# A relational graph layer on one core: a new order for the first twenty microseconds

## The chip, the cores and the metric

The kernel runs on one core of a Trainium2 chip. The metric is the device time of one execution in microseconds (us). A core has five engines that run their own instruction rows and meet only at semaphores: TensorE (PE, matrix products), VectorE (DVE), ScalarE (ACT), GpSimd (POOL) and SyncE (SP, which here only issues transfers). VectorE, ScalarE and GpSimd compute element by element. An engine that waits holds up everything behind it in its own row.

## The reference

```python
x = x + gnn(_layernorm(x), ...)      # x: 1250 x 1024, 20000 edges of 8 types
x = x + ffn(_layernorm(x), ...)
def _rgcn(x, edge_index, edge_type, weight, root, bias):
    msgs = x[src]
    out = x @ root + bias
    for r in range(weight.shape[0]):                       # 8 relations
        mask = (edge_type == r).astype(x.dtype)
        sums = segment_sum(msgs * mask[:, None], dst)
        cnt = segment_sum(mask, dst)
        out = out + sums / maximum(cnt, 1.0)[:, None] @ weight[r]
    return out
z = concatenate([u, x], axis=1) @ w_gate + b_gate          # u = _rgcn(...)
h = tanh(u) * z + x * (1.0 - z)
```

The second step is a layer of 1024 x 1024 with weights rounded to three values. Everything is float32.

## The kernel before

The 1250 nodes are ten tiles of 128 rows (the last has 98), numbered by `t` or `m`. The 1024 x 1024 matrices are cut into halves of 512 columns; one half is a "unit" (`u`, written as loop `n` and step `s`), and unit 0 is the first. A unit's weights are eight parts `k` of 128 x 512. For each tile and part TensorE makes three products of 512 columns (`products`): upper x by upper w, upper x by lower w, lower x by upper w, so that two values of reduced precision together carry a float32. A tile of a unit is 24 products into one of two banks `yb`; ScalarE copies the bank out (`take`) and SyncE stores it. Ten tiles make a unit, and twenty-two units follow one another, later ones with the gathered messages of the edges in between.

Unit 0 is special, since x is not there yet. For each node tile the work is:

- SyncE loads it (`load_x`) into `XA[t]` (tiles `agg`, `gath`, `extra`).
- VectorE makes its statistics (`statistics`: two halves and one combination), then for a group of tiles (`LN_GROUPS`) `roots`: it adds epsilon, ScalarE takes the square root (`sqrt_group`), VectorE makes the reciprocal and normalises each tile of the group in place (`normalise`).
- TensorE transposes it in eight pieces into the two banks `tb` (`transpose_tile`), at the places that `TRANSPOSE_AT` gives: `(m, k): t` means behind part `k` of tile `m`. Tile 0 is transposed ahead of everything.
- ScalarE copies each bank to `xt_hi`, the upper part (`tr_half`), and VectorE subtracts that from the bank to get `xt_lo`, the lower part (`split_x`). TensorE's first product of a tile waits for both of its `xt_lo` halves (`tr_lo`).

The weights of unit 0 are loaded to eight places (`first_stage`). ScalarE copies them to `w_hi` (`first_hi`), and GpSimd subtracts to get `w_lo`, one behind the other. Parts 6 and 7 are loaded only when the first two parts' places are free again. The weights of unit 1 are split during unit 0 in the same way, one part for each tile from `m` = 1 on.

The identity for the transposes is built by GpSimd, ahead of its `w_lo`. The order of each engine's row is written by hand, so what stands behind a wait is decided by the code.

Of the kernel before, what the change touches and what calls it, by code (L numbers as in the profile page):

```python
# [27 lines left out]
P = 128  # L28
# [4 lines left out]
KT = D // P  # L33
# [15 lines left out]
def nr(t):  # L49

    return min(TP, N - t * TP)


def build(nc, x, src, dst, etype, wall, bias, bgate, wffn, gamma, beta, out):
    ctx = ExitStack()
    with ctx:
# [66 lines left out]

        s_const = sem("s_const")
        s_x = [sem(f"s_x{t}") for t in range(NT)]
        s_dve = sem("s_dve")
# [211 lines left out]
        def _(sp):  # L338
# [6 lines left out]
            def load_first(k):  # L345

                if k >= 6:
                    sp.wait_ge(w_lo_done, k - 5)
                sp.dma_start(first_stage[k], wall[k * P:(k + 1) * P, :]).then_inc(w_first[k], 16)

            for t in range(2):
                load_x(t)
                load_first(t)
            for k in range(2, 6):
                load_first(k)
            load_x(2)
            load_first(6)
            load_x(3)
            load_first(7)
            for t in range(4, NT):  # L360
                load_x(t)

            for n, (first, iters, units, _, half) in enumerate(LOOPS):
# [86 lines left out]
        def _(pe):  # L450
# [18 lines left out]
            def ranks():  # L469

                w2 = 2 * EC
                pe.wait_ge(s_const, 7)
# [35 lines left out]

            pe.wait_ge(s_const, 5)
            for n, (first, iters, units, pairs, half) in enumerate(LOOPS):  # L510
                with loop(pe, iters) as i:
                    for s in range(units):
                        for m in range(NT):
                            u = i * units + (first + s)
                            if n == 0 and s == 0:
                                if m == 0:
                                    pe.wait_ge(xl_ready, 1)
                                    transpose_tile(XA[0], 0, 0)
                                pe.wait_ge(tr_lo, 2 * (m + 1))
                            todo = [(i * (2 * sum(pairs)) + (2 * before(n) + c + half * CH), c % 2,  # L520
# [104 lines left out]
        def _(act):  # L625
# [30 lines left out]
            act.sem_inc(y_free, 2)  # L656
            for k in range(3):
                first_hi(k)
            sqrt_group(0)
            for k in range(3, 6):  # L660
                first_hi(k)
            for h in range(2):
                tr_half(h, 0, h)
            for k in range(6, KT):
                first_hi(k)

            for n, (first, iters, units, pairs, half) in enumerate(LOOPS):
                with loop(act, iters) as i:
                    for s in range(units):
                        u = i * units + (first + s)  # L670
                        for m in range(NT):
                            if n == 0 and s == 0:
                                for k in range(KT):
                                    if (m, k) in TRANSPOSE_AT:
                                        t = TRANSPOSE_AT[m, k]
                                        for h in range(2):
                                            tr_half(2 * t + h, t, h)
                                if m in (0, 3):
                                    sqrt_group(1 if m == 0 else 2)
                            def next_weights():  # L680
# [25 lines left out]
                            if (n, s) != (4, 1) and not late(n, s * NT + m):  # L706
                                if n == 0 and s == 0 and m == 0:
                                    act.wait_ge(w_lo_done, 4)
# [77 lines left out]
        def _(dve):  # L786
            steps = [0]

            def done(ins):
# [3 lines left out]
                dve.wait_ge(s_dve, steps[0])  # L793

            dve.sem_inc(agg_added, MB)
            done(dve.memset(mv[:, NT - 1, :], 0.0))

            def row_stats(tile, mean_var, n):
# [26 lines left out]

            for t in range(2):
                statistics(t)
            roots(0)
            for t in range(2):
                split_x(t)  # L830
            for t in range(2, 5):
                statistics(t)
            roots(1)
            split_x(2)
            statistics(5)
            statistics(6)
            split_x(3)
            statistics(7)
            statistics(8)
            split_x(4)  # L840
            statistics(9)
            roots(2)
            for t in range(5, NT):
# [337 lines left out]
        @block.gpsimd  # L1181
        def _(pool):
            pool.iota(iota[:, :], pattern=[[1, CH]], base=0, channel_multiplier=0,
                      allow_small_or_imprecise_dtypes=True).then_inc(s_const, 1)
            pool.memset(idx_all[:, :, :], 0).then_inc(s_const, 1)
            for m in (ident, ident_b):
                pool.memset(m[:, :], 1.0).then_inc(s_const, 1)
            pool.wait_ge(s_const, 4)
            pool.affine_select(out=ident[:, :], in_=ident[:, :], compare_op=ALU.is_equal, fill=0.0, base=0,
                               pattern=[[-1, P]], channel_multiplier=1)  # L1190
            pool.affine_select(out=ident_b[:, :], in_=ident_b[:, :], compare_op=ALU.is_equal, fill=0.0, base=0,
# [7 lines left out]

            for k in range(KT):  # L1200
                pool.wait_ge(w_hi_done, k + 1)
                pool.tensor_tensor(w_lo[:, 0, k, :], first_stage[k], f(w_hi[:, 0, k, :]), ALU.subtract).then_inc(w_lo_done, 1)

            def triangles():
# [3 lines left out]
                pool.memset(low_tri, 1.0).then_inc(s_const, 1)  # L1208
                pool.wait_ge(s_const, 6)
                pool.affine_select(out=low_tri, in_=low_tri, compare_op=ALU.is_gt, fill=0.0, base=0,  # L1210
# [136 lines left out]
```

## Time and profile before

| | |
|---|---|
| median of 3 runs | 1562.66 us (1561.8 to 1564.09) |
| the profiled execution's own time | 1563.04 us |
| its span, first to last instruction | 1561.3 us |
| TensorE busy | 1502.3 us, 96% of the span |
| VectorE, GpSimd, ScalarE busy | 991.2, 754.8, 559.4 us |
| first unit's first product | 15.72 us after the start |

The engine that is busy nearly all the time is TensorE, and the page's chain of work that ended last goes through it for 85% of the span. A busy product in the trace is longer (0.39 us) than the step from one product to the next (0.23 us), since products overlap; the steps between starts tell the pace.

### The profile page before, as it was taken

How to read it: one execution, taken by the hardware profiler on the slowest of the kernel's cores; microseconds unless marked ns; L12 is line 12 of the kernel's file. 1: busy time of each engine (PE TensorE's matmuls, PEld its weight loads, DVE VectorE, ACT ScalarE, POOL GpSimd, SP SyncE). 2: the span in 40 equal slices, each digit the busy share in tenths (PEclk: the TensorE clock that was granted, in tenths of full speed). 3: DMA queues.
4: the chain of work that ended last, by engine and by line, in shares of the span. 5: the costliest groups of instructions: out<-in, count | busy, mean ns of one | idle time of the engine just before them, and what ended most of it. 6: DMA issues, size and time to landing. Idle time of an engine off the chain costs nothing.

```text
span 1561.3 us, 21842 instructions
## 1 busy us (share of the span) xinstructions
PE 1502.3 (96%) x6780; PEld 1181.7 (76%) x6780; DVE 991.2 (63%) x1776; ACT 559.4 (36%) x907; POOL 754.8 (48%) x677
## 2 busy tenths in 40 slices
PE   6999999999999999999999999999979999978978
PEld 5877877777777778787787877878757878757854
DVE  6466904984885365555345556538868888556886
ACT  3311222111111233433233433325534555436652
POOL 3223312222322577777547777626646656066630
PEclk9999999999999999999999999999999999988989
DMA  6343532222212555555545655657786777653313
GB/s 219 108 154 105 171 115 91 82 67 72 82 65 80 155 168 177 162 181 159 157 139 162 177 162 164 173 178 239 227 207 166 220 229 225 193 177 122 116 64 132
DMA packets 106102, 235.78 MB, mean 151 GB/s; under 512 B 20525, under 2 KB 22180, under 8 KB 105994
## 3 DMA queue, kind: packets, MB, share of 16 engines
q0 software_dynamic: 38368, 107.06, 25.0%
q1 hardware_dynamic: 67626, 127.41, 23.9%
q8 instruction: 52, 0.85, 0.2%
q14 instruction: 56, 0.46, 0.1%
HBM read 173.32 MB, written 63.64 MB: 152 GB/s over the span
## 4 chain that ended last, share of the span: by engine, by line
PE 85%; DVE 4%; DMA 4%; issue 3%; POOL 2%; ACT 1%; DVEq 0%; SPq 0%; POOLq 0%; ACTq 0%
PE yb L505 23%; PE yb L507 22%; PE yb L506 22%; PE ab L486 3%; PE ab L487 2%; PE perm_b L496 2%; PE yb L619 1%; DMA w_stage<-in_weights 1%; PE cnt_b L486 1%; PE perm_b L486 1%; PE cnt_b L487 1%; PE perm_b L487 1%; PE ab L619 1%; DMA gath<-y_dram,idx_all 1%; DMA agg<-in_ffn_weight 1%
## 5 line engine op out<-in xcount | busy, mean ns | idle before, releaser
L505 PE MATMUL yb<-w_hi,xt_hi 128*128 128x512 f32 (+1 forms) x1680 | 668.7, 398 | 2.2 <-DVE xt_lo L333 2.2
L507 PE MATMUL yb<-w_hi,xt_lo 128*128 128x512 f32 (+1 forms) x1680 | 663.2, 395 | 0.0
L506 PE MATMUL yb<-w_lo,xt_hi 128*128 128x512 f32 (+1 forms) x1680 | 662.3, 394 | 0.0
L505 PEld LDWEIGHTS yb<-w_hi,xt_hi 128*128 128x128 f32 (+1 forms) x1680 | 313.3, 186 | 78.2 <-DVE xt_lo L333 3.4
L507 PEld LDWEIGHTS yb<-w_hi,xt_lo 128*128 128x128 f32 (+1 forms) x1680 | 312.7, 186 | 77.6
L506 PEld LDWEIGHTS yb<-w_lo,xt_hi 128*128 128x128 f32 (+1 forms) x1680 | 313.2, 186 | 75.2
L649 ACT ACTIVATE evict<-yb 128x512 f32<-128x512 f32 (+1 forms) x190 | 113.2, 596 | 691.0 <-PE yb L507 691.0
L1233 POOL DMA_INDIRECT gath<-y_dram,idx_all x264 | 263.5, 998 | 146.2 <-DVE msg_lo L993 65.7
L1197 POOL TENSOR_TENSOR w_lo<-w_stage,w_hi 128x512 fp32r<-128x512 f32 x64 | 106.8, 1668 | 322.4 <-ACT w_hi L633 308.2
L1230 POOL DMA_INDIRECT w_slot<-inv_dram,idx_all x176 | 177.0, 1006 | 92.5 <-issue 40.5
L993 DVE SCALAR_TENSOR_TENSOR msg_lo<-gath,w_slot,msg_hi 128x512 fp32r<-128x512 f32 x132 | 99.2, 751 | 142.1 <-ACT msg_hi L701 141.1
L701 ACT ACTIVATE msg_hi<-gath,idx_all 128x512 fp32r<-128x512 f32 x132 | 95.4, 724 | 104.6 <-PE ab L487 65.0
L993 DVE SCALAR_TENSOR_TENSOR msg_lo<-gath,idx_all,msg_hi 128x512 fp32r<-128x512 f32 x132 | 99.4, 753 | 44.0 <-ACT msg_hi L701 43.6
L991 DVE TENSOR_SCALAR onehot<-iota,low_s 128x128 fp32r<-128x128 f32 x352 | 101.9, 289 | 22.1 <-PE ab L487 11.9
L633 ACT ACTIVATE w_hi<-w_stage 128x512 fp32r<-128x512 f32 x168 | 104.3, 622 | 10.4 <-DMA w_stage<-in_weights 10.3
L1233 POOL DMA_INDIRECT extra<-y_dram,idx_all x88 | 87.1, 990 | 40.1 <-issue 19.7
L956 DVE TENSOR_TENSOR agg<-iota,extra 125x880 f16<-125x880 f32 x32 | 35.3, 1104 | 100.7 <-DVEq L942 55.8
L701 ACT ACTIVATE msg_hi<-gath,w_slot 128x512 fp32r<-128x512 f32 x132 | 89.0, 716 | 22.5 <-PE ab L487 15.7
L486 PE MATMUL ab<-msg_hi,onehot 128*128 128x512 f32 x176 | 70.0, 398 | 10.0 <-DVE msg_lo L993 10.0
L487 PE MATMUL ab<-msg_lo,onehot 128*128 128x512 f32 x176 | 69.6, 395 | 0.0
L1052 DVE TENSOR_TENSOR w_lo<-w_stage,w_hi 128x512 fp32r<-128x512 f32 x64 | 43.9, 686 | 33.5 <-ACT w_hi L633 33.3
L1003 DVE TENSOR_TENSOR agg<-agg,ab 128x512 f32 x88 | 60.4, 686 | 7.0 <-issue 3.5
(245 smaller groups left out, 1590.2 us busy)
## 6 DMA issues: line engine op xcount, KB each, us to landing
w_stage<-in_weights SPq DMA_DIRECT2D x174, 256.0 KB, 3.6
y_dram<-evict SPq DMA_DIRECT2D x144, 256.0 KB
agg<-in_ffn_weight POOLq DMA_DIRECT2D x16, 512.0 KB, 4.4
rz_dram<-evict SPq DMA_DIRECT2D x27, 256.0 KB
agg<-in_x SPq DMA_DIRECT2D x9, 512.0 KB, 5.0
agg<-rz_dram SPq DMA_DIRECT2D x9, 512.0 KB, 3.4
gath<-y_dram,idx_all POOLq DMA_INDIRECT x264, 3.9
gath<-in_x SPq DMA_DIRECT2D x8, 512.0 KB, 5.1
```

The source lines that it names most:

```text
L486: pe.matmul(mb[b][0:TP, :], onehot[:, e, 0:TP], msg_hi[:, e, :], start=e == 0, stop=False)
L487: pe.matmul(mb[b][0:TP, :], onehot[:, e, 0:TP], msg_lo[:, e, :], start=False, stop=e == 1).then_inc(agg_mm, 1)
L505: pe.matmul(o, xh, w_hi[:, s, k, :], start=k == 0, stop=False)
L506: pe.matmul(o, xh, w_lo[:, s, k, :], start=False, stop=False)
L507: return pe.matmul(o, xl, w_hi[:, s, k, :], start=False, stop=k == KT - 1)
L633: act.activation(w_hi[:, s, k, :], w_stage[:, k % STG, :], ACT.Copy).then_inc(w_hi_done, 1)
L649: act.activation(evict[0:n, b, :], yb[b][0:n, :], ACT.Copy).then_inc(y_free, 1)
L701: act.activation(msg_hi[:, e, :], gslot[s6], ACT.Copy, scale=scale).then_inc(msg_hi_done, 1)
L993: dve.scalar_tensor_tensor(msg_lo[:, e, :], gslot[s6], factor, f(msg_hi[:, e, :]), ALU.mult, ALU.subtract).then_inc(msg_lo_done, 1)
L1197: pool.tensor_tensor(w_lo[:, s, k, :], w_stage[:, k % STG, :], f(w_hi[:, s, k, :]), ALU.subtract).then_inc(w_lo_done, 1)
L1230: pool.indirect_dma_start(out=w_slot[:, s8, :], out_offset=None, in_=inv_dram, in_offset=bass.IndirectOffsetOnAxis(ap=idx_all[:, 1, c:c + ...
L1233: pool.indirect_dma_start(out=gslot[s8], out_offset=None, in_=y_dram[half], in_offset=bass.IndirectOffsetOnAxis(ap=idx_all[:, 0, c:c + 1], ...
```

## The change

Five things, all in the first stretch of the program.

1. The identity is built by VectorE (a running sum of ones, a transposition of 32 x 32 blocks, and four comparisons), with a semaphore `ident_set` of its own. GpSimd builds only `ident_b`, behind its parts of `w_lo`.
2. Node tile 0 is normalised as a group by itself, and the other groups are smaller: six groups in place of three. The order of statistics, roots and `split_x` on VectorE is new, and so is the place of ScalarE's square roots. A square root of one column of zeros stands ahead of everything on ScalarE, so that the table is loaded there.
3. The eight `w_lo` parts of unit 0 are shared: VectorE makes parts 0, 1, 4 and 5, GpSimd 2, 3, 6 and 7. Parts 6 and 7 have places of their own (`X1`), so all eight loads are issued without a wait; x tiles 8 and 9 now wait until those places and the zeros are free. SyncE counts `w_lo_done` up for the whole unit.
4. TensorE runs products that nobody reads, of a block of zeros, into a free bank: 22 at the start, 6 behind tile 0's transposes, 6 behind tile 1's.
5. The places of the transposes of tiles 1, 2 and 3 are later: (0, 7), (1, 6), (2, 5) in place of (0, 1), (1, 5), (2, 3).

```diff
-        TRANSPOSE_AT = {(0, 1): 1, (1, 5): 2, (2, 3): 3, (3, 3): 4, (4, 5): 5, (5, 1): 6, (5, 5): 7, (6, 1): 8, (6, 5): 9}
-        LN_GROUPS = ((0, 2), (2, 5), (5, NT))
-        first_stage = [w_stage[:, 2, :], w_stage[:, 3, :], evict[:, 0, :], evict[:, 1, :]] + [w_stage[:, k, :] for k in range(STG)]
+        TRANSPOSE_AT = {(0, 7): 1, (1, 6): 2, (2, 5): 3, (3, 3): 4, (4, 5): 5, (5, 1): 6, (5, 5): 7, (6, 1): 8, (6, 5): 9}
+        LN_GROUPS = ((0, 1), (1, 2), (2, 3), (3, 5), (5, 7), (7, NT))
+        first_stage = [w_stage[:, 2, :], w_stage[:, 3, :], evict[:, 0, :], evict[:, 1, :], w_stage[:, 0, :], w_stage[:, 1, :],
+                       X1[:, 0:H], X1[:, H:D]]
+        zeros = X0.bitcast(BF16)[:, 0:H]
...
-            for t in range(2):
+            load_x(0)
+            for k in range(4):
+                load_first(k)
+            load_x(1)
+            for k in range(4, KT):
+                load_first(k)
+            for t in range(2, NT - 2):
                 load_x(t)
...
+            sp.wait_ge(first_lo_v, 4)
+            sp.wait_ge(first_lo_g, 4)
+            sp.wait_ge(zeros_used, 1)
+            for t in (NT - 2, NT - 1):
                 load_x(t)
+            sp.sem_inc(w_lo_done, KT)
...
-            pe.wait_ge(s_const, 5)
+            def idle_products(count):
+
+                for _ in range(count):
+                    pe.matmul(perm_b[:, :], zeros[:, 0:P], zeros, start=True, stop=True)
+
+            pe.wait_ge(zeros_set, 1)
+            idle_products(22)
+            pe.wait_ge(ident_set, 1)
...
                                     transpose_tile(XA[0], 0, 0)
+                                    idle_products(6)
...
-                                if m == 0:
+                                if n == 0 and s == 0 and m == 0:
+                                    pe.wait_ge(*((first_lo_v, 2 * (k // 4) + k % 2 + 1) if k % 4 < 2 else
+                                                 (first_lo_g, 2 * (k // 4) + k % 2 + 1)))
+                                elif m == 0:
                                     pe.wait_ge(w_lo_done, u * KT + (k + 1))
...
                                     transpose_tile(XA[t], 2 * t, t)
+                                    if t == 1:
+                                        idle_products(5)
+                                        pe.matmul(perm_b[:, :], zeros[:, 0:P], zeros, start=True, stop=True).then_inc(zeros_used, 1)
...
+            act.wait_ge(warm_set, 1)
+            act.activation(gmx[:, :], gmx[:, :], ACT.Sqrt)
+            for k in range(2):
                 first_hi(k)
             sqrt_group(0)
-            for k in range(3, 6):
+            for k in range(2, 6):
                 first_hi(k)
             for h in range(2):
                 tr_half(h, 0, h)
             for k in range(6, KT):
                 first_hi(k)
+            sqrt_group(1)
...
+                                if n == 0 and s == 0 and m < len(LN_GROUPS) - 2:
+                                    sqrt_group(m + 2)
...
+            ones, row = low_s[:, 0:P], low_s[:, 0:32]
+            done(dve.memset(ones, 1.0))
+            done(dve.memset(ident[:, :], 0.0))
+            done(dve.tensor_tensor_scan(ident[:, :], ident[:, :], ones, 0.0, ALU.add, ALU.add))
+            done(dve.transpose(row, ident[:, 0:32]))
+            for q in range(4):
+                part = slice(32 * q, 32 * q + 32)
+                ins = dve.tensor_scalar(ident[part, :], ident[part, :], row[part, 0:1], float(32 * q), ALU.subtract, ALU.is_equal)
+            ins.then_inc(ident_set, 1)
```

The order of the rows changes at three places. The first is VectorE, from its start to the lower half of tile 0's transposed x (`xt_lo`); the names are the written tile and the read ones, `mv` are means and roots. Before:

```order
L801 BN_STATS stats<-agg 128x6 x2
L802 BN_AGGR mv<-stats 128x2
L801 BN_STATS stats<-agg 128x6 x2
L802 BN_AGGR mv<-stats 128x2
L816 TENSOR_SCALAR mv<-mv 128x2
L818 RECIPROCAL mv<-mv 128x2
L807 TENSOR_SCALAR agg<-agg,mv 128x1024 x2
L333 TENSOR_TENSOR xt_lo<-tb,xt_hi 128x4x128 x4
```

And of the change:

```order
L838 BN_STATS stats<-agg 128x6 x2
L839 BN_AGGR mv<-stats 128x2
L853 TENSOR_SCALAR mv<-mv 128x1
L855 RECIPROCAL mv<-mv 128x1
L844 TENSOR_SCALAR agg<-agg,mv 128x1024
L865 TENSOR_TENSOR w_lo<-w_stage,w_hi 128x512 x2
L341 TENSOR_TENSOR xt_lo<-tb,xt_hi 128x4x128 x2
L865 TENSOR_TENSOR w_lo<-w_stage,w_hi 128x512 x2
```

Tile 1's statistics moved behind tile 0's `xt_lo`, and four subtractions for `w_lo` came in.

The second place is VectorE from `xt_lo` of tile 3 on to that of tile 5. Before, where tiles 5 and 6 have had their statistics already:

```order
L333 TENSOR_TENSOR xt_lo<-tb,xt_hi 128x4x128 x2
L801 BN_STATS stats<-gath 128x6 x2
L802 BN_AGGR mv<-stats 128x2
L801 BN_STATS stats<-extra 128x6 x2
L802 BN_AGGR mv<-stats 128x2
L333 TENSOR_TENSOR xt_lo<-tb,xt_hi 128x4x128 x2
L801 BN_STATS stats<-extra 98x6 x2
L802 BN_AGGR mv<-stats 98x2
L816 TENSOR_SCALAR mv<-mv 128x5
L818 RECIPROCAL mv<-mv 128x5
```

And of the change, from the same `xt_lo` of tile 3:

```order
L341 TENSOR_TENSOR xt_lo<-tb,xt_hi 128x4x128 x2
L838 BN_STATS stats<-gath 128x6 x2
L839 BN_AGGR mv<-stats 128x2
L838 BN_STATS stats<-gath 128x6 x2
L839 BN_AGGR mv<-stats 128x2
L853 TENSOR_SCALAR mv<-mv 128x2
L855 RECIPROCAL mv<-mv 128x2
L844 TENSOR_SCALAR gath<-gath,mv 128x1024 x2
L341 TENSOR_TENSOR xt_lo<-tb,xt_hi 128x4x128 x2
L838 BN_STATS stats<-gath 128x6 x2
L839 BN_AGGR mv<-stats 128x2
L838 BN_STATS stats<-extra 128x6 x2
```

The statistics of tiles 5 and 6 moved from ahead of tile 3's `xt_lo` to behind it; then come statistics of tiles 7 (the last `gath`), 8 and 9, a group of roots and three normalisations ahead of tile 5's `xt_lo`.

The third place is ScalarE, up to the first `xt_hi`. Before:

```order
L637 ACTIVATE w_hi<-w_stage 128x512 x2
L637 ACTIVATE w_hi<-evict 128x512
L654 ACT_TABLE_LOAD
L654 ACTIVATE mv<-mv 128x2
L637 ACTIVATE w_hi<-evict 128x512
L637 ACTIVATE w_hi<-w_stage 128x512 x2
L628 ACTIVATE xt_hi<-tb 128x4x128 x2
```

And of the change:

```order
L681 ACT_TABLE_LOAD
L681 ACTIVATE sm<-sm 128x1
L660 ACTIVATE w_hi<-w_stage 128x512 x2
L677 ACTIVATE mv<-mv 128x1
L660 ACTIVATE w_hi<-evict 128x512 x2
L660 ACTIVATE w_hi<-w_stage 128x512 x2
L651 ACTIVATE xt_hi<-tb 128x4x128 x2
```

The square root stands one `w_hi` earlier and there is one table load in place of two; six copies to `w_hi` still stand ahead of `xt_hi`.

## Rows read from the trace of the kernel before

**Rows 1.** The page: span, TensorE busy, share of engines in the last-ending chain.
```profile
span 1561.3 us, 21842 instructions
PE 1502.3 (96%) x6780; PEld 1181.7 (76%) x6780; DVE 991.2 (63%) x1776; ACT 559.4 (36%) x907; POOL 754.8 (48%) x677
...
PE 85%; DVE 4%; DMA 4%; issue 3%; POOL 2%; ACT 1%; DVEq 0%; SPq 0%; POOLq 0%; ACTq 0%
```

**Rows 2.** TensorE's waits: line, releaser, us in total, times, longest.
```profile
PE yb L505 <- DVE xt_lo L333: 2.2, 3, 1.4
```

**Rows 3.** Timeline (start, us, line; wait in brackets); a window, GB/s last.
```profile
4.75 1.42 DVE L801 BATCH_NORM_STATS2 stats<-agg 128x6 f32<-128x512 f32 x2 [3.72 <-DMA agg<-in_x]
...
8.36 0.63 ACT L637 ACTIVATE w_hi<-w_stage 128x512 fp32r<-128x512 f32 x1 [2.45 <-DMA w_stage<-in_weights]
...
9.00:10.00 1.00, 0.00 (x0) 0.00 (x0) 0.58 (x3) 0.95 (x2) 0.00 (x0) 1.00 1.08 424
```

**Rows 4.** Timeline, from GpSimd's first instruction to the first product.
```profile
10.09 0.28 POOL L1183 IOTA iota<- 128x176 f32 x1 [9.57 <-issue]
...
11.41 2.50 DVE L807 TENSOR_SCALAR agg<-agg,mv 128x1024 f32<-128x1024 f32 x2
...
15.72 0.79 PE L505 MATMUL yb<-w_hi,xt_hi 128*128 128x512 f32 x1 [1.42 <-DVE xt_lo L333]
```

**Rows 5.** Timeline, TensorE's products of tiles 0 and 1.
```profile
17.17 0.63 PE L505 MATMUL yb<-w_hi,xt_hi 128*128 128x512 f32 x1
...
19.50 0.48 PE L505 MATMUL yb<-w_hi,xt_hi 128*128 128x512 f32 x1
...
20.05 0.39 PE L507 MATMUL yb<-w_hi,xt_lo 128*128 128x512 f32 x1
...
23.75 0.40 PE L505 MATMUL yb<-w_hi,xt_hi 128*128 128x512 f32 x1
...
27.69 0.40 PE L507 MATMUL yb<-w_hi,xt_lo 128*128 128x512 f32 x1
```

**Rows 6.** Timeline, tile 2 from its transposes to its first product.
```profile
28.18 1.09 PE L457 MATMUL tb<-ident,agg 128*128 128x128 f32 x8
28.87 1.09 ACT L628 ACTIVATE xt_hi<-tb 128x512 fp32r<-128x512 f32 x2 [1.32 <-PE tb L457]
...
29.02 0.48 PE L505 MATMUL yb<-w_hi,xt_hi 128*128 128x512 f32 x1
...
30.85 0.50 PE L505 MATMUL yb<-w_hi,xt_hi 128*128 128x512 f32 x1 [0.18 <-DVE xt_lo L333]
```

**Rows 7.** Timeline, VectorE's parts, and TensorE's first product of tile 5.
```profile
26.65 0.17 DVE L816 TENSOR_SCALAR mv<-mv 128x3 f32<-128x3 f32 x1
...
27.31 2.26 DVE L807 TENSOR_SCALAR agg<-agg,mv 128x1024 f32<-128x1024 f32 x3
...
30.71 1.41 DVE L801 BATCH_NORM_STATS2 stats<-gath 128x6 f32<-128x512 f32 x2
...
32.40 1.42 DVE L801 BATCH_NORM_STATS2 stats<-gath 128x6 f32<-128x512 f32 x2
...
35.06 1.29 DVE L333 TENSOR_TENSOR xt_lo<-tb,xt_hi 128x512 fp32r<-128x512 f32 x2 [0.99 <-ACT xt_hi L628]
...
50.99 0.51 PE L505 MATMUL yb<-w_hi,xt_hi 128*128 128x512 f32 x1 [0.58 <-DVE xt_lo L333]
```

**Rows 8.** Windows (PE busy first; granted clock last but two), and one wait.
```profile
109.20:114.50 5.30, 5.30 (x13) 4.24 (x14) 4.61 (x5) 0.00 (x0) 0.00 (x0) 0.50 0.00 0
114.50:120.00 5.50, 5.50 (x25) 4.45 (x24) 5.47 (x2) 1.12 (x2) 4.54 (x2) 1.00 0.19 63
...
1258.00:1261.40 3.40, 1.89 (x9) 1.23 (x8) 2.12 (x5) 2.34 (x4) 0.51 (x2) 1.00 0.92 309
...
1372.13 1.11 PE L466 MATMUL tb<-ident,extra 128*128 128x128 f32 x4 [3.92 <-DVE xt_lo L333]
...
1370.60:1377.00 6.40, 4.87 (x16) 4.20 (x17) 4.30 (x7) 3.94 (x8) 0.00 (x0) 0.50 0.83 292
```

More of the change, by code:

```diff
@@ L124, in build @@
         s_const = sem("s_const")
+        zeros_set = sem("zeros_set")
+        zeros_used = sem("zeros_used")
+        warm_set = sem("warm_set")
+        ident_set = sem("ident_set")
+        first_lo_v = sem("first_lo_v")
+        first_lo_g = sem("first_lo_g")
         s_x = [sem(f"s_x{t}") for t in range(NT)]
@@ L471, in ranks @@
                 w2 = 2 * EC
-                pe.wait_ge(s_const, 7)
+                pe.wait_ge(s_const, 6)
                 pe.wait_ge(oh_tile, 1)
@@ L656, in _ @@
             act.sem_inc(y_free, 2)
-            for k in range(3):
+            act.wait_ge(warm_set, 1)
+            act.activation(gmx[:, :], gmx[:, :], ACT.Sqrt)
+            for k in range(2):
                 first_hi(k)
             sqrt_group(0)
-            for k in range(3, 6):
+            for k in range(2, 6):
                 first_hi(k)
@@ L707, in _ @@
                                 if n == 0 and s == 0 and m == 0:
-                                    act.wait_ge(w_lo_done, 4)
+                                    act.wait_ge(first_lo_g, 2)
                                 take(stored(u) + m, u * NT + (m + 1), m % 2, n > 0 or s > 0 or m > 1, nr(m))
+                                if n == 0 and s == 0 and m < len(LN_GROUPS) - 2:
+                                    sqrt_group(m + 2)
                             if (n, s) == (5, 1) and m in (7, 8):
@@ L793, in done @@
                 dve.wait_ge(s_dve, steps[0])
+            dve.memset(zeros, 0.0).then_inc(zeros_set, 1)
+            dve.memset(gmx[:, :], 0.0).then_inc(warm_set, 1)
             dve.sem_inc(agg_added, MB)
             done(dve.memset(mv[:, NT - 1, :], 0.0))
+            ones, row = low_s[:, 0:P], low_s[:, 0:32]
[7 more added lines that the diff above has]
+            ins.then_inc(ident_set, 1)
             def row_stats(tile, mean_var, n):
@@ L823, in split_x, with first_lo @@
                 lo_half(dve, 2 * t, t)
-            for t in range(2):
-                statistics(t)
+            def first_lo(k):
+                dve.wait_ge(w_hi_done, k + 1)
+                dve.tensor_tensor(w_lo[:, 0, k, :], first_stage[k], f(w_hi[:, 0, k, :]), ALU.subtract).then_inc(first_lo_v, 1)
+            statistics(0)
             roots(0)
[L829 to L832, printed above, removed]
+            first_lo(0)
+            first_lo(1)
+            split_x(0)
+            first_lo(4)
+            first_lo(5)
+            statistics(1)
             roots(1)
+            split_x(1)
+            statistics(2)
+            roots(2)
+            statistics(3)
             split_x(2)
+            statistics(4)
+            roots(3)
+            split_x(3)
             statistics(5)
             statistics(6)
-            split_x(3)
-            statistics(7)
-            statistics(8)
+            roots(4)
             split_x(4)
-            statistics(9)
-            roots(2)
+            for t in range(7, NT):
+                statistics(t)
+            roots(5)
             for t in range(5, NT):
@@ L1182, in _ @@
         def _(pool):
+            for k in (2, 3, 6, 7):
+                pool.wait_ge(w_hi_done, k + 1)
+                pool.tensor_tensor(w_lo[:, 0, k, :], first_stage[k], f(w_hi[:, 0, k, :]), ALU.subtract).then_inc(first_lo_g, 1)
             pool.iota(iota[:, :], pattern=[[1, CH]], base=0, channel_multiplier=0,
@@ L1185, in _ @@
             pool.memset(idx_all[:, :, :], 0).then_inc(s_const, 1)
[L1186 to L1190, printed above, removed]
+            pool.memset(ident_b[:, :], 1.0).then_inc(s_const, 1)
+            pool.wait_ge(s_const, 3)
             pool.affine_select(out=ident_b[:, :], in_=ident_b[:, :], compare_op=ALU.is_equal, fill=0.0, base=0,
@@ L1198, in w_split_lo @@
                                    ).then_inc(w_lo_done, 1)
-            for k in range(KT):
-                pool.wait_ge(w_hi_done, k + 1)
-                pool.tensor_tensor(w_lo[:, 0, k, :], first_stage[k], f(w_hi[:, 0, k, :]), ALU.subtract).then_inc(w_lo_done, 1)
             def triangles():
@@ L1208, in triangles @@
                 pool.memset(low_tri, 1.0).then_inc(s_const, 1)
-                pool.wait_ge(s_const, 6)
+                pool.wait_ge(s_const, 5)
                 pool.affine_select(out=low_tri, in_=low_tri, compare_op=ALU.is_gt, fill=0.0, base=0,
```

12 lines of the change are left out of this document (removed).

## The prediction

> **What bounds the kernel now.** I read the page first. TensorE is busy 96% of the span and the chain that ended last is 85% TensorE's [rows 1], so a microsecond taken out of TensorE's row at the start comes off the end, as long as what feeds it comes earlier too. Then I read the list of TensorE's waits, to find whom its products wait for in the first unit [rows 2]. Last I read the start in order of time. The reader is to see three things there: what the first product waits for, at what pace the first products run, and when VectorE is late for a later tile.
>
> The first product starts at 15.72, and the wait before it is for xt_lo [rows 4]. The first products are 0.63 us long, later ones 0.39, and from 20.05 to 27.69 there are 33 steps of 0.2315 us [rows 5]. The record of the granted clock begins only after this stretch, so pace is the evidence there: at 109 to 120 us a stretch of 13 products in 5.3 us stands beside a granted clock of 0.50 and one of 25 in 5.5 us beside 1.00 [rows 8], that is 1.2 and 2.4 GHz, one product every 0.41 to 0.46 us (twice 0.2315) or every 0.2315. Tile 1's first product is at 23.75, tile 2's at 30.85 and tile 5's at 50.99, the last after a 0.58 us wait for VectorE [rows 5, 6, 7]. In the list of waits TensorE's products wait for xt_lo three times, 2.2 us in all [rows 2]; these are the 1.42 ahead of the first, 0.18 at 30.85 and this 0.58. Behind 50.99 unit 0 has none.
>
> **What the change does to the first product.** Tile 0's statistics end at about 6.4 as before (x0 starts them at 4.75) [rows 3]. It no longer waits for tile 1's statistics, for a second table load or for GpSimd's identity, which came only after GpSimd's first 9.57 us [rows 4]. Square root behind the second w_hi, reciprocal and a normalisation of 0.75 us (2.26 for three [rows 7]) give a normalised tile at about 8.1. But the first product needs xt_hi too, and ScalarE's row now holds all of w_hi 0 to 5 ahead of it. Part 5 comes behind x0, five parts and x1. Before, x0, w0, x1 and w1 had landed by 8.36 [rows 3]; that is six quarter megabytes, the same amount as x0 and w0 to w3 now. Four more (x1, w4, w5) at the 424 GB/s of 9 to 10 us [rows 3] take 0.62 us each: w5 lands at 10.9. Its copy takes 0.63 us [rows 3], so xt_hi starts at 11.5, and from there to a first product it is 1.98 us (28.87 to 30.85) [rows 6]. The first product starts at 13.5, 2.2 us earlier; 13.0 if the queue moves faster, 14.0 if slower.
>
> The identity on VectorE (ten small instructions, estimated at 0.2 us each from the small ones of [rows 7], 2 to 3 us in all) lies in the wait for x0 and costs nothing. If it took twice as long it would still end before the transposes at 8.1 need it. The parts of w_lo: GpSimd has two done by 12.7, after its start at 10.1, and two more behind w_hi 6 and 7, at about 16; products reach part 6 only at 17.7. VectorE's four, estimated at the 0.65 us of one half of xt_lo (1.29 for two [rows 7]), lie in its wait for xt_hi and behind it. All hidden. Here two engines work on the same memory together: two normalisations beside GpSimd's first subtractions took 2.50 us, three without them 2.26 us [rows 4, 7], so 0.5 us more for each. The Trainium skill (GPSIMD Engine Reference, "Key points") says that GpSimd shares its memory interfaces with VectorE and contends with its instructions that read two tensors; by that rule the trace agrees, and VectorE's parts 4 and 5 would be slower beside GpSimd's part 6. With 0.5 us more for each of the two, VectorE's tile 1 is still ready in time (below).
>
> **From there to tile 5.** Tile 0 takes 24 x 0.2315 = 5.56 us at the full clock and ends at 19.05. VectorE has by then done w_lo 4 and 5 (1.4), statistics of tile 1 (1.69, from 30.71 to 32.40), its root steps (0.66, from 26.65 to 27.31) and its normalisation (0.75) [rows 7]: 13.5 + 4.5 = 18.0, in time. Tile 1's transposes now come behind the last product of tile 0, and nothing covers them: from transposes to the next product 2.67 us (28.18 to 30.85) [rows 6]. The six unused products (1.4 us) lie inside this. Tile 1 starts at 21.7, against 23.75: 2.0 gained. Tile 2's transposes are behind seven parts, so 21 x 0.2315 + 2.67 = 7.5: tile 2 at 29.2, against 30.85. Tile 3's are behind six: 18 x 0.2315 + 2.67 = 6.8: tile 3 at 36.0. Before it was 30.85 + 24 x 0.2315 + 0.84 (transposes 28.18 to 29.02 [rows 6]) = 37.2. So 1.2 us is left.
>
> Now the step that decides. At 36.0 VectorE ends xt_lo of tile 3. Before it gives xt_lo of tile 5 it has, in its new order, statistics of tiles 5, 6, 7, 8 and 9 (5 x 1.69), two groups of root steps (2 x 0.66), five normalisations (5 x 0.75) and xt_lo of tiles 4 and 5 (2 x 1.29): 8.45 + 1.32 + 3.75 + 2.58 = 16.1 us [rows 7]. Tile 5 starts at 52.1. TensorE would need 2 x (5.56 + 0.84) = 12.8 us, that is 48.8. Before, VectorE did statistics 5 and 6 ahead of xt_lo of tile 3 (30.71 against 35.06 [rows 7]), and so had 14.6 us of work and waits between there and 50.99. The sum: the first product 2.2 earlier, and tile 5 1.1 later. Behind it both kernels issue the same on every engine, and what comes later (edges, FFN weights, ranks) hangs on tile counts of unit 0, so 1.1 us stays to the end. Bounds of this: 0.6 (w5 early) to 1.8 us (w5 late, contention on a normalisation).
>
> **The clock.** The 22 unused products start at about 1.1. If the clock rises 3.8 us later, as from 15.72 to 19.50 [rows 4, 5], they end near 8, if it does not rise, at 10.5. Tile 0's transposes and six more end between 10.3 and 11.3, and TensorE then stands 2.2 to 3.2 us before the first product. A second stand, of some 2.9 us in two pieces, mostly one, is ahead of tile 5. What does a stand do to the clock? In 1258.0 to 1261.4 TensorE stood 1.51 us (3.40 less 1.89 busy) and the clock stayed at 1.00; a wait of 3.92 us ended at 1372.13 inside a stretch at 0.50 [rows 8]. Mine lie between. The price of one fall: the 13 products in 5.3 us would have taken 3.0, so 2.3 us; at the start six products and eight transposes took 3.8 (15.72 to 19.50) where 6 x 0.2315 + 0.84 = 2.2 would do, so 1.6 us [rows 4, 5, 8]. That zeros raise the clock as data do is not in the trace. The Trainium skill (TensorE: Matmul & The Clock Gate, Part 1) says that the throttled clock is the default and that activity releases it; no run here shows it for zeros.
>
> **The cases.**
> - A, 37%: the steps above, with no fall of the clock. The span is 1561.3 + 1.1, and the profiled execution's 1563.04 becomes 1564.1. That execution was 0.4 over the median of 1562.66, so I say 1563.8.
> - B, 27%: one of the two stands lowers the clock. For it: both are longer than 1.51 us; against it: both are shorter than 3.92. 1563.8 + 1.6 to 2.3 = 1565.4 to 1566.1.
> - C, 11%: both do: 1567.0 to 1568.4. This is the slowdown that a measurement would see, and its mechanism is the stands, not the work; it decides once the clock has fallen twice.
> - D, 8%: the zeros do not raise the clock. Then the 22 products take 22 x 0.43 = 9.5 us, to 10.6, the transposes end at about 12.4 (1.09 at the full clock [rows 6], up to twice that) and six more at 15.0: the first product is 1.5 later than above, and tile 0 starts slow as before, 1.6: 1563.8 + 1.5 + 1.6 = 1566.9 or a little more.
> - E, 12%: VectorE is not late for tile 5, because its small steps overlap or its statistics run ahead in waits that I count as full. Then TensorE alone sets tile 5 at 48.8, and it is 2.2 us earlier than before: 1560.5. Against it: the rows of VectorE from 35.06 to 50.99 are nearly gapless sums of the same parts.
> - The last 5%: effects elsewhere, of either sign.
>
> **The numbers.** About 0.2%, 3.1 us, is what a measurement of this kernel can tell from no change: under 1559.5 or over 1565.8. Faster: a third of E and some of the rest, 7%. Slower: half of B, all of C and D, 34%. Within: 59%. The range reaches from E to the lower edge of C, 1560.4 to 1567.3; it leaves out nearly all of C, half of E and a part of D and of the rest, 2 in 10. A's own range is 1563.3 to 1564.5.
>
> **What would show it.** First product at 13.0 to 14.0, released by xt_lo; w_hi 5 released by its transfer at about 10.9; tile 1's first product near 21.7 with eight transposes and six unused products ahead of it; tile 2 near 29.2, tile 3 near 36.0; a TensorE wait for xt_lo of 2 to 3 us ahead of tile 5 at 52, where it was 0.58. Then the steps 0.43 or 0.23 us behind each stand say whether the clock fell. I am wrong if tile 5 starts before 51, if w_hi 5 is not what holds xt_hi, or if a gain at tile 5 is lost or found again at the ranks near 104 us.

## The result and the profile after

The changed kernel is slower: 1567.67 us in the median of five runs, against 1561.8 for five of the kernel before, a ratio of 1.0042 with a 95% interval of 1.0026 to 1.0058, that is 4.1 to 9.1 us (the two medians alone differ by 5.9). Run again later it was 1.0063 (1.0041 to 1.0085). The forecast was 1563.8 us in a range of 1560.4 to 1567.3, most likely too little to be told from no change.

The page after, answering to [rows 1]:

```profile
span 1565.5 us, 21924 instructions
...
PE 1513.4 (97%) x6813; PEld 1184.8 (76%) x6814; DVE 1000.2 (64%) x1796; ACT 557.9 (36%) x910; POOL 746.2 (48%) x671
```

TensorE is busier by 11 us and does no more useful work. Nearly all of it is the unused products: the rows below have 28 of the 34, in 7.72 and 1.46 us. A weight load (PEld) stands ahead of each product and shows the pace where products are put together in one row.

The start of the changed kernel in order of time, answering to [rows 3, 4]: start, duration, engine and line, with the wait ahead in brackets.

```profile
1.26 7.72 PE L521 MATMUL perm_b<-extra 128*128 128x512 bf16 x22 [1.26 <-DVE extra L821]
...
6.79 0.15 PEld L521 LDWEIGHTS perm_b<-extra 128*128 128x128 bf16 x1 [0.28 <-issue]
7.10 1.39 PEld L521 LDWEIGHTS perm_b<-extra 128*128 128x128 bf16 x7 [0.16 <-issue]
...
8.36 1.28 DVE L865 TENSOR_TENSOR w_lo<-w_stage,w_hi 128x512 fp32r<-128x512 f32 x2
...
8.82 1.04 PE L466 MATMUL tb<-ident,agg 128*128 128x128 f32 x8
...
9.70 1.46 PE L521 MATMUL perm_b<-extra 128*128 128x512 bf16 x6
10.18 1.26 ACT L660 ACTIVATE w_hi<-w_stage 128x512 fp32r<-128x512 f32 x2 [1.31 <-DMA w_stage<-in_weights]
11.34 1.07 ACT L651 ACTIVATE xt_hi<-tb 128x512 fp32r<-128x512 f32 x2
...
13.00 2.96 POOL L1233 TENSOR_TENSOR w_lo<-extra,w_hi 128x512 fp32r<-128x512 f32 x2 [1.00 <-ACT w_hi L660]
13.16 3.35 DVE L865 TENSOR_TENSOR w_lo<-w_stage,w_hi 128x512 fp32r<-128x512 f32 x2
13.30 0.50 PE L514 MATMUL yb<-w_hi,xt_hi 128*128 128x512 f32 x1 [2.15 <-DVE xt_lo L341]
```

ScalarE waits 1.31 us for w4, and only when w_hi 4 and 5 are made does it turn to xt_hi. The first product is at 13.30, 2.4 us earlier than before. VectorE's w_lo 4 and 5, beside GpSimd's, took 3.35 us for the two; its parts 0 and 1, most of them ahead of GpSimd's first (at 9.23), took 1.28.

The middle of unit 0, with VectorE's last work ahead of tile 5, answering to [rows 7]:

```profile
23.15 0.50 PE L514 MATMUL yb<-w_hi,xt_hi 128*128 128x512 f32 x1 [0.28 <-DVE xt_lo L341]
...
30.79 0.50 PE L514 MATMUL yb<-w_hi,xt_hi 128*128 128x512 f32 x1 [0.95 <-DVE xt_lo L341]
...
36.33 1.29 DVE L341 TENSOR_TENSOR xt_lo<-tb,xt_hi 128x512 fp32r<-128x512 f32 x2 [1.81 <-ACT xt_hi L651]
...
49.63 1.07 ACT L651 ACTIVATE xt_hi<-tb 128x512 fp32r<-128x512 f32 x2
...
49.97 0.81 DVE L844 TENSOR_SCALAR gath<-gath,mv 128x1024 f32<-128x1024 f32 x1
...
50.70 2.48 DVE L844 TENSOR_SCALAR extra<-extra,mv 128x1024 f32<-128x1024 f32 x2
...
53.09 1.27 DVE L341 TENSOR_TENSOR xt_lo<-tb,xt_hi 128x512 fp32r<-128x512 f32 x2
54.42 0.53 PE L514 MATMUL yb<-w_hi,xt_hi 128*128 128x512 f32 x1 [3.36 <-DVE xt_lo L341]
```

The tile's two xt_hi halves were copied from 49.63 to 50.70; VectorE did three normalisations first, and its xt_lo began at 53.09. Tile 5 starts at 54.42, 3.4 us later than before. Here is the granted clock (last column but two) of stretches of the changed kernel; the first number behind the length is TensorE's busy time, with its instructions:

```profile
7.20:13.80 6.60, 4.45 (x25) 2.54 (x23) 4.02 (x7) 4.65 (x10) 3.57 (x3) 1.00 1.04 413
14.00:17.20 3.20, 3.20 (x9) 2.52 (x8) 3.17 (x4) 0.00 (x0) 2.99 (x6) 0.50 1.02 416
17.40:20.50 3.10, 3.10 (x15) 2.46 (x14) 1.78 (x5) 0.20 (x1) 0.00 (x0) 1.00 0.34 139
51.30:54.40 3.10, 0.00 (x0) 0.00 (x0) 3.07 (x4) 0.40 (x1) 1.27 (x1) 1.00 0.51 169
55.00:58.20 3.20, 3.20 (x12) 2.63 (x12) 0.00 (x0) 0.23 (x1) 0.00 (x0) 0.50 0.02 5
```

The 1.00 of the first of these stretches proves nothing: the record of the granted clock reads 1.00 up to its first change, also from 1.3 to 6 us, where the unused products ran at the slow pace, one weight load every 0.43 us. Up to there the pace is the evidence. It turned at 7.1 us, from where seven weight loads took 1.39 us, and tile 0's eight transposes took 1.04 us where they take 1.94 without the unused products (a_no_unused below). So the products of zeros raised the clock to 2.4 GHz early. It was back at 1.2 GHz just behind the first product, after the stand of 2.15 us, and once more behind tile 5's first product, after 3.36 us. Both stands of the forecast lowered it: case C.

Where this ends: ScalarE's last copy out of unit 0 (98 rows), before and after.

```profile
82.38 0.60 ACT L649 ACTIVATE evict<-yb 98x512 f32<-98x512 f32 x1 [4.93 <-PE yb L507]
```

```profile
87.41 0.60 ACT L672 ACTIVATE evict<-yb 98x512 f32<-98x512 f32 x1 [4.94 <-PE yb L516]
```

Unit 0 ends 5.0 us later. From there to the end it took 1478.9 us before (1561.3 less 82.4) and 1478.1 after, though single stretches differ. So in this pair of executions the loss is in unit 0. In a second execution of the changed kernel, with unit 0 ending at 88.0, the rest took 1483.1, and of the 6.6 and 9.9 us that the two ratios stand for unit 0 holds 5.0 and 5.6; what lies behind it comes at the end of the experiments. I use this row below for each kernel: two executions of one kernel differ there by 0.1 to 0.6 us, where whole executions differ by several.

### The profile page after: what moved, and what is told of

Read it like the earlier page. It is cut to its first block, busy times and chain, and to the rows that moved or that the text cites. A ratio compares the mean times of both kernels' runs of the same rounds, so it can differ in the third digit from the quotient of the medians.

```text
span 1565.5 us, 21924 instructions
## 1 busy us (share of the span) xinstructions
PE 1513.4 (97%) x6813; PEld 1184.8 (76%) x6814; DVE 1000.2 (64%) x1796; ACT 557.9 (36%) x910; POOL 746.2 (48%) x671
## 4 chain that ended last, share of the span: by engine, by line
PE 86%; DVE 5%; DMA 4%; issue 2%; POOL 2%; ACT 1%; SPq 0%; DVEq 0%; POOLq 0%; ACTq 0%
PE yb L514 23%; PE yb L516 23%; PE yb L515 22%; PE ab L495 3%; PE ab L496 3%; PE perm_b L505 2%; PE yb L642 1%; PE perm_b L495 1%; PE perm_b L496 1%; PE cnt_b L495 1%; PE cnt_b L496 1%; PE ab L642 1%; DMA gath<-y_dram,idx_all 1%; DMA agg<-in_ffn_weight 1%; DMA w_stage<-in_weights 1%
```

## The experiments

In each table line: the end of unit 0 by the row above (before 82.4 and 82.5, changed 87.4), and the ratio of times to the kernel before with its 95% interval.

| kernel | end of unit 0 | ratio |
|---|---|---|
| changed kernel | 87.4, again 88.0 | 1.0042 (1.0026 to 1.0058), again 1.0063 (1.0041 to 1.0085) |
| a_fill | 85.4 | 1.0027 (1.0015 to 1.0039) |
| a_roots_late | 82.3, again 81.9 | 1.0018 (1.0009 to 1.0027) |
| a_no_unused | 87.4 | 1.0047 (1.0033 to 1.0061) |
| b_warm | 80.9 | 0.9986 (0.9976 to 0.9995) |
| a_share | 88.9 | 1.0033 (1.0018 to 1.0047) |
| c_order | 77.4, again 77.7 | 0.9978 (0.9969 to 0.9988) |
| c_best | 77.8 | 0.9985 (0.9974 to 0.9995) |
| d_early | 75.3 | 0.9965 (0.9953 to 0.9977) |
| before_again | 82.5 | 0.9999 (0.9988 to 1.0010) |

**No stand for TensorE (a_fill).**

```diff
-                                    idle_products(6)
+                                    idle_products(16)
...
+                                if m == 5:
+                                    for _ in range(14):
+                                        pe.matmul(perm_b[:, :], xt_hi[:, 0, 0:P], w_hi[:, 0, 0, :], start=True, stop=True)
                                 pe.wait_ge(tr_lo, 2 * (m + 1))
```

> The changed kernel with 10 more unused products behind tile 0's transposes and 14 unused products (of real data, 0.23 us each) in the wait ahead of tile 5. Clock theory: TensorE no longer stands 2.15 us and 3.36 us, the clock stays high through both, and the products of tile 0 and of tile 5 run in steps of 0.23 us. Tile 0's products end 1.7 us earlier, but tile 1's normalisation (19.56) allows its transposes only 1.0 us earlier; behind tile 5 another 1.65 us: 2.6 us less than the changed kernel. Rival, the wait alone costs and the clock is incidental: the same within 0.5 us, since the order of VectorE is untouched and tile 5 still starts at about 54.4.

Its stretches in the same columns: behind the first product, and behind tile 5's.

```profile
13.70:17.00 3.30, 3.30 (x15) 2.69 (x15) 3.30 (x3) 0.09 (x1) 3.30 (x5) 1.00 1.02 420
50.30:53.90 3.60, 3.55 (x16) 2.54 (x14) 3.60 (x5) 0.94 (x2) 1.29 (x1) 1.00 0.43 138
54.00:58.00 4.00, 4.00 (x22) 3.39 (x23) 1.26 (x2) 1.09 (x2) 0.00 (x0) 1.00 0.01 4
```

Neither fall is there: 15 products begin in the first 3.3 us, where the changed kernel had 9 in 3.2. Unit 0 ends 2.0 us earlier. That is the price of the two falls, a little under the 2.6 of the clock theory and far over the rival's 0.5. The starts of tiles 1 and 5 divide it:

```profile
19.99 1.09 PE L466 MATMUL tb<-ident,agg 128*128 128x128 f32 x8 [0.52 <-DVE agg L847]
...
22.66 0.50 PE L514 MATMUL yb<-w_hi,xt_hi 128*128 128x512 f32 x1 [0.28 <-DVE xt_lo L341]
...
53.99 0.50 PE L514 MATMUL yb<-w_hi,xt_hi 128*128 128x512 f32 x1
```

Tile 5 starts 0.4 us earlier than in the changed kernel, and that is all the first fall cost: here TensorE waits 0.52 us for VectorE's normalised tile 1 instead. The other 1.6 us are the second fall, behind tile 5's start. What is left, 3.0 us over the kernel before, is the work itself.

**The order at tile 5 (a_roots_late).**

```diff
-            roots(5)
-            for t in range(5, NT):
+            split_x(5)
+            roots(5)
+            for t in range(6, NT):
                 split_x(t)
...
-                                if n == 0 and s == 0 and m < len(LN_GROUPS) - 2:
-                                    sqrt_group(m + 2)
+                                if n == 0 and s == 0 and m in (0, 1, 2, 4):
+                                    sqrt_group(5 if m == 4 else m + 2)
```

> The changed kernel with one thing moved: VectorE does xt_lo of tile 5 ahead of the roots and the three normalisations of tiles 7 to 9 (and ScalarE's square root for them one tile later). Theory of VectorE's order: 0.4 + 3.3 us of VectorE's row no longer stand ahead of tile 5, TensorE's wait of 3.36 us becomes under 0.5, the clock does not fall there: 3.4 + 1.65 = 4.5 to 5.0 us less than the changed kernel, about the time of the kernel before. Rival, tile 5 is held by something else (ScalarE's xt_hi, the transposes): under 1 us less.

Tile 5's first product, TensorE's row:

```profile
50.91 0.50 PE L514 MATMUL yb<-w_hi,xt_hi 128*128 128x512 f32 x1 [0.26 <-DVE xt_lo L341]
```

The 3.36 us wait is 0.26, and unit 0 ends 5.1 us earlier. The moved xt_lo accounts for 4.7 of that, the wait and the clock fall behind it. The other 0.4 is luck: in this execution the clock didn't fall ahead of the first product either, in a stand of 3.06 us. The whole time followed with 3.7 us (1.0042 to 1.0018), so it is still slower than before by 2.8 us though unit 0 ends alike.

**No unused products (a_no_unused).** All three places removed, with the loads' wait for them.

> The changed kernel without any unused product. Theory that they do warm the clock, but that the stand ahead of the first product gives it back: the first product stays at 13.3, the clock rises some 3.5 to 6 us behind it instead of at 17.3, so 0 to 1.3 us slower than the changed kernel, and tile 1's normalisation, not the clock, sets part of it. Rival, the unused products are in the way (they delay tile 0's transposes at 8.82 or tile 1's first product): 0.3 to 1 us faster.

The same end, 87.4. Tile 0's transposes ran at the slow clock (1.94 us for the eight) but in the wait for xt_hi; the first product was at 13.34 and the pace rose at 16.89. In the changed kernel it rose at 17.28. So in the changed kernel, where the clock fell again in the stand behind them, the 34 unused products bought nothing.

**Unused products alone (b_warm).** The kernel before with zeros, 38 products ahead of the identity's wait and 8 behind tile 0's transposes.

```diff
+            pe.wait_ge(zeros_set, 1)
+            idle_products(38)
             pe.wait_ge(s_const, 5)
...
                                     transpose_tile(XA[0], 0, 0)
+                                    idle_products(8).then_inc(zeros_used, 1)
```

> The kernel before with unused products alone: 38 of zeros from the start to about 12.4 us, 8 behind tile 0's transposes (two x tiles' loads wait for them, which is hidden). Nothing else of the change. Clock theory: the clock is high when the first product starts at about 15.3, tile 1 starts at about 21.7 instead of 23.75, and all later tiles keep this: 2.0 us faster than the kernel before, 1.5 to 2.6. Rival, VectorE's order sets tile 2 and tile 5 in any case: under 0.7 us faster.

Here they leave no stand, and they help. The rows are the last unused ones and the first product:

```profile
13.68 1.89 PE L515 MATMUL perm_b<-extra 128*128 128x512 bf16 x7
15.57 0.50 PE L509 MATMUL yb<-w_hi,xt_hi 128*128 128x512 f32 x1
15.91 0.40 PE L510 MATMUL yb<-w_lo,xt_hi 128*128 128x512 f32 x1
```

Unit 0 ends 1.5 us earlier, the least that was expected, and the kernel is 0.14% faster, 0.8 to 3.7 us by its interval. The edit that did nothing in the changed kernel pays where it lasts up to the first product.

**The two w_lo parts back to GpSimd (a_share).**

The waits for these parts follow the same numbers.

```diff
-            for k in (2, 3, 6, 7):
+            for k in (2, 3, 4, 5, 6, 7):
...
-            first_lo(4)
-            first_lo(5)
             statistics(1)
```

> The changed kernel with parts 4 and 5 of w_lo back on GpSimd (VectorE keeps 0 and 1). Theory that these two on VectorE, which took 3.35 us beside GpSimd's instead of 1.3, hold tile 1's normalisation but not the end: VectorE starts tile 1's statistics at 13.2 instead of 16.4, tile 1's transposes come right behind tile 0's products, at about 20.3 instead of 20.5, and since VectorE's order sets tile 5 from tile 3 on, unit 0 ends within 0.5 us of the changed kernel's 87.4. Rival, the sharing is the main loss: unit 0 ends 2 to 3 us earlier.

Not faster, and not within the expected 0.5 us: 88.9. In this execution the clock was low for 6.8 us from 12.7 on and not for 3.4. All of the 1.5 us lies ahead of tile 1, whose first product came at 24.61 in place of 23.15; from there to the end of unit 0 both kernels took 64.3 us. So the rival's gain of 2 to 3 us is out. What the sharing costs can be read from two other traces. In the changed kernel tile 1 was normalised at 19.56 and its transposes began at 20.54, right behind tile 0's last product, so there the sharing held nothing. In a_fill, with the clock high, the transposes waited 0.52 us for VectorE.

**Another order (c_order), and fuller cover (c_best).** With a_share's edit, the square roots as in a_roots_late, no unused products behind tile 1 (the zeros are freed behind tile 0's six, in c_best fourteen), and:

```diff
-        TRANSPOSE_AT = {(0, 7): 1, (1, 6): 2, (2, 5): 3, (3, 3): 4, (4, 5): 5, ...
+        TRANSPOSE_AT = {(0, 5): 1, (1, 4): 2, (2, 3): 3, (3, 3): 4, (4, 4): 5, ...
...
             roots(1)
+            statistics(2)
             split_x(1)
-            statistics(2)
             roots(2)
             statistics(3)
+            statistics(4)
             split_x(2)
-            statistics(4)
             roots(3)
+            statistics(5)
             split_x(3)
-            statistics(5)
             statistics(6)
             roots(4)
             split_x(4)
             for t in range(7, NT):
                 statistics(t)
-            roots(5)
-            for t in range(5, NT):
+            split_x(5)
+            roots(5)
+            for t in range(6, NT):
                 split_x(t)
```

> The changed kernel with VectorE's order such that it does its statistics in its waits for xt_hi (2 ahead of xt_lo of tile 1, 4 ahead of that of 2, 5 ahead of that of 3, and roots of 7 to 9 behind xt_lo of tile 5), transposes of tiles 1 to 5 at (0,5), (1,4), (2,3), (3,3), (4,4), and w_lo 4 and 5 on GpSimd. Unused products 22 and 6 as in the changed kernel, none behind tile 1. Theory that the order of the feeding engines is what the change got wrong: the clock falls once, by the stand ahead of the first product; tile 1 starts at 20.8 to 21.5, tile 5 at 46.5 to 47.5 instead of 54.4, with no wait over 0.5 us, and unit 0 ends near 78.5 instead of 87.4: 8 to 9 us less than the changed kernel, 3 to 4 us less than the kernel before. Rival, other engines (x transfers, ScalarE) then take over: under 4 us less than the changed kernel.

> The same with 14 instead of 6 unused products behind tile 0's transposes, so that TensorE does not stand ahead of the first product. Clock theory: no fall of the clock in unit 0, tile 1 at about 20.2, tile 5 at 45.8 to 46.2, unit 0 ends near 77.3: 1.2 us less again, 5 us less than the kernel before (ratio 0.997). Rival, VectorE's row is late for the earlier tiles now: no more than 0.4 us less than with 6.

TensorE's waits of c_order up to 100 us, all of them (line, releaser, us in total, times, longest):

```profile
PE yb L514 <- DVE xt_lo L341: 2.6, 2, 2.3
PE perm_b L521 <- DVE extra L818: 1.3, 1, 1.3
PE tb L466 <- DVE agg L841: 0.5, 1, 0.5
```

Behind the first product only 0.3 us of waiting for xt_lo is left. Unit 0 ends at 77.4, 10.0 us ahead of the changed kernel and more than expected, since the clock didn't fall; 5.0 us ahead of the kernel before, of which the whole time shows 3.4 (1.9 to 4.8). The order, the places of the transposes and the sharing were changed together, so what each gives beyond a_roots_late is not shown. More cover (c_best) didn't help: no fall was there to avoid. Its first product came at 13.65 in place of 13.32, but not because of the longer row: it still waited 1.20 us for xt_lo, behind a weight part that ScalarE could copy only at 10.47 in place of 10.20.

**xt_hi first (d_early).** c_order with ScalarE's `tr_half` of tile 0 ahead of `first_hi(4)`:

```diff
-            for k in range(2, 6):
+            for k in range(2, 4):
                 first_hi(k)
             for h in range(2):
                 tr_half(h, 0, h)
-            for k in range(6, KT):
+            for k in range(4, KT):
                 first_hi(k)
```

> The reordered kernel (c_order) with ScalarE's two copies to xt_hi ahead of w_hi 4 and 5 instead of behind them. Theory that only ScalarE's row, which waits there for w_hi 4's transfer, holds the first product at 13.3 us: xt_hi at 9.4, first product at 11.3 to 11.6, then w_lo 4 to 7 on GpSimd hold single parts for under 1 us in all, tile 1 starts at 18.3 to 18.9, unit 0 ends at 75.5 to 76.5: 1.0 to 1.9 us less than c_order, ratio to before 0.996 to 0.997. TensorE stands only 0.3 us ahead of the first product, so the clock does not fall there in any execution. Rival, x1's arrival and VectorE's row set tile 1: unit 0 ends within 0.5 us of c_order's 77.4.

ScalarE, VectorE and TensorE of d_early at this place:

```profile
8.98 1.07 ACT L648 ACTIVATE xt_hi<-tb 128x512 fp32r<-128x512 f32 x2
...
9.60 1.29 DVE L341 TENSOR_TENSOR xt_lo<-tb,xt_hi 128x512 fp32r<-128x512 f32 x2 [0.33 <-ACT xt_hi L648]
10.29 1.33 ACT L657 ACTIVATE w_hi<-w_stage 128x512 fp32r<-128x512 f32 x2 [0.25 <-DMA w_stage<-in_weights]
...
10.94 0.50 PE L514 MATMUL yb<-w_hi,xt_hi 128*128 128x512 f32 x1 [0.37 <-DVE xt_lo L341]
```

First product at 10.94 with a stand of 0.37 us, unit 0 done at 75.3, both a little earlier than expected. The ratio is 0.9965 (0.9953 to 0.9977), 5.5 us less than before, and clear of the changed kernel by more than both intervals. It is the fastest version here at the end of unit 0; its interval of whole times still overlaps that of c_order (0.9969 to 0.9988).

**Second executions.** before_again, after_again, c_order_again and roots_late_again are the same kernels once more, the last two as one execution each, so only their traces are used.

> The kernel before, unchanged, run as if it were another. It shows how far the comparison itself and the rest of the program (behind unit 0) differ between executions: ratio 1.000 within its interval, unit 0 ends at 82.4 plus up to 1.7 us, as the clock's first rise comes sooner or later, and the rest from there to the end differs from 1478.9 us by up to 3 us. If the rest came out the same within 0.5 us, then the further 1 to 3 us by which the variants of the changed kernel are slower than their unit 0 explains would be a real effect of theirs.

> The changed kernel once more, for a second trace. Clock theory: the moments at which the clock can fall stand at another place against the program in each execution, so the two stands (2.15 and 3.4 us) cost another amount each time: unit 0 ends between 85.4 (no fall, as in a_fill) and 90. The order of VectorE does not vary: between the end of tile 3's xt_lo and that of tile 5 there are 16.7 us again, within 0.3. Ratio 1.002 to 1.006.

> c_order once more, for a second trace. In the first the clock did not fall in the 2.34 us stand ahead of the first product and unit 0 ended at 77.4. Clock theory: in another execution it can fall there; unit 0 then ends at 79 to 80.5 with everything else the same. Rival, the clock does not fall for such a stand at all: 77.4 again within 0.3.

> a_roots_late once more, for a second trace. Its timed runs were 2.8 us slower than the kernel before though its unit 0 ended at the same time (82.3 against 82.4), in an execution in which the clock did not fall in unit 0. Clock theory: it falls in others, at the stand ahead of the first product or the one ahead of tile 4 or 5, and unit 0 ends at 84 to 86. Rival, its loss is behind unit 0: unit 0 ends at 82.3 again and the rest takes 1481 to 1482 us, against 1479 of the kernel before.

after_again again lowered the clock at both stands (first of 3.27 us) and took 16.8 us between the two xt_lo; unit 0 ended at 88.0. c_order_again and roots_late_again did not fall, in stands of 3.08 and 2.81 us: the rival was right for both. The stand ahead of the first product lowered the clock in the changed kernel, in after_again and in a_share (2.15, 3.27 and 3.11 us), and in none of the four executions of c_order and a_roots_late (2.34, 3.08, 3.06 and 2.81 us). The stand ahead of tile 5, of 3.36 to 3.38 us, lowered it in all four executions that had it, these three and a_no_unused.

Behind unit 0 the times are 1478.9 and 1479.1 us for the kernel before, 1477.4 for b_warm, and for the variants of the changed kernel 1475.4 to 1483.8. In the slower ones, a wait for one message's lower half near 1340 us is longer. It is 0.17 and 0.15 us in the traces of before, and 2.29 to 3.26 in the four with the longest rest (1483.0 to 1483.8: after_again, a_fill, roots_late_again, c_order_again). This is c_order_again's, with a clock fall behind it:

```profile
1335.94 0.50 PE L495 MATMUL perm_b<-msg_hi,onehot 128*128 128x512 f32 x1 [3.26 <-DVE msg_lo L1037]
```

Why it is longer is open. a_roots_late's 2.8 us lie behind unit 0 (1481.7 and 1483.0 us in its two traces), but only 1.0 of them in this wait in the first trace, where it is 1.18; where the others lie is not shown. The same holds for the part of the changed kernel's loss that unit 0 doesn't explain.

## Why the prediction was wrong

Two steps failed, of nearly the same size: the work between the first product and tile 5, which the sum took 1.9 us too short, and the clock, which the likeliest case took as not falling and which cost 2.0 us.

**First product: right in time, one part off in the cause.** 13.30 against 13.5, held by ScalarE's row as said, and freed by d_early. But the forecast had w_hi 5 held by its transfer until 10.9; it was w_hi 4, until 10.18, and w_hi 5 followed without a wait.

**Sharing of w_lo: mis-sized.** "All hidden", and 0.5 us for each as the most. VectorE's two took 3.35 us in place of the 1.4 in the sum, each up to 1.76 against 0.65 for one alone. Tile 1 was normalised at 19.6 and not at 18.0. Without any clock fall (a_fill) tile 1 then starts at 22.7 instead of the 21.7 forecast, 0.52 us of it a wait for VectorE, and tile 3's xt_lo ends at 37.1 instead of 36.0.

The Trainium skill's rule of shared memory interfaces (GPSIMD Engine Reference, "Key points") pointed at just this place, and the trace agrees: 3.35 us for two subtractions beside GpSimd's, 1.28 for the two ahead of them. The row that the forecast took as agreeing was of a normalisation, which reads one tensor, and its 0.5 us was too little for a subtraction, which reads two.

**VectorE's order ahead of tile 5: right in kind, short in size.** 16.1 us forecast between the two xt_lo, 16.7 to 16.8 in the traces; the missing part is again a normalisation beside GpSimd (2.48 us for two against 1.53). a_roots_late shows that this order is what holds tile 5.

**The sum without a fall: +1.1 forecast, +3.0 measured (a_fill).** 1.1 of the difference was there at tile 3 and about 0.7 came in front of tile 5.

**The clock: the step that took the result out of the range.** The likeliest case was "no fall of the clock", with 37%, and both falling was given 11%. Both fell, in both executions of the changed kernel. Their price is 2.0 us (87.4 less 85.4), less than the 3.2 to 4.6 of case C, because the first fall lay partly in VectorE's delay of tile 1. So 1.1 + 1.9 + 2.0 = 5.0 us is the end of unit 0. Case C's time of 1567.0 to 1568.4 holds the measured median partly by luck, with less from the clock and more from the work than I wrote. And a fall ahead of the first product isn't certain: it came in both executions of the changed kernel, but not in four of variants with a stand as long.

**Behind unit 0: a term put at nothing.** "Both kernels issue the same on every engine" behind tile 5, so its lateness was to stay as it was to the end. Of the measured 6.6 us, unit 0 holds 5.0, and a_roots_late, whose unit 0 ends as before, is still 2.8 us slower. What costs this is open.

**Zeros and the clock: case D is out.** Unused products of zeros raised it to 2.4 GHz at 7.1 us, by the pace of the weight loads. The Trainium skill (TensorE: Matmul & The Clock Gate, Part 1) says that activity releases the throttle; this trace agrees, for zeros too.

**Case E is out:** VectorE didn't keep up; only another order made it (c_order).

## What to carry to other kernels

Splitting a group to start the first tile earlier pays only if the later tiles' small work goes into the feeding engine's waits; count that engine's row between two hand-overs and compare it with the consumer's. Two engines on element-wise work of the same kind are not two engines' worth: here a 0.65 us subtraction took up to 1.76 beside the other's. Unused products are sure to be worth something only if they reach up to the first real one; with a stand of 2.2 to 3.3 us behind them the clock fell again in three of seven executions here.

## What the runs showed of the hardware

- Stands of TensorE of 2.15, 3.11 and 3.27 us ahead of the first product were followed by a fall to 1.2 GHz, and stands of 2.34, 2.81, 3.06 and 3.08 us at the same place were not. Four of 3.36 to 3.38 us ahead of tile 5 all were. Between 2.15 and 3.27 us the outcome was not fixed by the length in these traces.
- The record of the granted clock read 1.00 from the start up to its first change, also where the pace of one weight load or product every 0.43 us shows 1.2 GHz. A 1.00 ahead of the first change tells nothing.
- VectorE's small operations are held up beside GpSimd too: one `TENSOR_SCALAR` on three columns took 1.15 us in a_roots_late, from 50.77 to 51.92, while GpSimd subtracted from 50.60 to 51.89, against 0.17 us for one of this kind in [rows 7]. It ended just behind GpSimd's subtraction, as if it had waited for it.
- The time behind unit 0 spread over 8.4 us between the executions of these kernels, more than the change itself moved, so 2 us are seen at the place and hardly in the total.
